# Dealing the picked keys among 32 lanes ahead of an edge sweep of 38 slots, adding groups a slot later, and loading the edges early

**Profiler page.** The page is one execution under the profiler, slowest core; times in us unless marked ns, Lnnn a source line. Parts: engine busy times, 40 slices in busy tenths (PEclk is TensorE's granted clock), DMA queues, the critical chain, the costliest instruction groups (busy, mean ns, idle before and its releaser), DMA issues. The chain is left out here.

```text
span 1819.5 us, 29529 instructions
## 1 busy us (share of the span) xinstructions
PE 1343.0 (74%) x8706; PEld 946.8 (52%) x8706; DVE 1253.5 (69%) x4027; ACT 716.9 (39%) x1360; POOL 828.3 (46%) x997
## 2 busy tenths in 40 slices
PE   4999200635899999994679999932897796987963
PEld 2667100634455555541467777732775575766751
DVE  5775599678576776753667778676775567677656
ACT  1222000100222222221566667511675575765753
POOL 2110000300555555554667776115776675766720
PEclk9999655557899999997799999965999898988986
DMA  3000200220333333346101110000223223333553
GB/s 103 1 0 0 92 0 0 70 70 13 98 92 106 101 92 110 97 99 132 30 25 34 31 27 23 0 15 7 38 49 83 59 56 109 78 77 94 71 56 144
DMA packets 123244, 108.35 MB, mean 60 GB/s; under 512 B 18347, under 2 KB 108633, under 8 KB 120730
## 3 DMA queue, kind: packets, MB, share of 16 engines
q1 hardware_dynamic: 84158, 65.61, 11.5%
q0 software_dynamic: 19776, 21.83, 8.9%
q10 hardware_dynamic: 19228, 19.91, 3.9%
HBM read 69.94 MB, written 37.36 MB: 59 GB/s over the span
## 5 line engine op out<-in xcount | busy, mean ns | idle before, releaser
L1602 POOL DMA_INDIRECT gat_edge_rows<-src_table,gat_edge_sidx x336 | 341.5, 1016 | 144.6 <-issue 106.3
L519 POOL DMA_INDIRECT mix_xs<-x_table,mix_from_i x152 | 152.2, 1001 | 41.5 <-issue 36.6
L614 ACT ACTIVATE mix_S<-mix_ps 128x512 f32<-128x512 f32 (+1 forms) x109 | 64.9, 596 | 220.7 <-PE mix_ps L557 214.0
L1718 PEld LDWEIGHTS gat_psum_psY<-graph_w,gat_edge_H 128*128 128x128 f32 x1024 | 142.1, 215 | 12.1 <-issue 9.6
L1718 PE MATMUL gat_psum_psY<-graph_w,gat_edge_H 128*128 128x128 f32 x1024 | 141.8, 298 | 0.0
L2027 POOL DMA_INDIRECT att_got<-y_table,att_at_i x128 | 123.6, 966 | 39.9 <-issue 39.1
L515 POOL COPY mix_from_i<-moe_fetched 128x4 int32 (+1 forms) x38 | 48.9, 1288 | 195.7 <-PE mix_psX L545 124.4
L1707 PE MATMUL gat_psum_ps<-all_xnT,graph_w 128*128 128x512 f32 x256 | 123.4, 604 | 3.9 <-ACT gat_edge_H L1629 3.9
L1727 PE MATMUL gat_psum_acc<-gat_edge_spreadv,gat_edge_LO 128*128 128x160 f32 x672 | 118.3, 323 | 8.2 <-DVE gat_sums L1797 6.1
L1686 PE MATMUL gat_psum_psT<-const_ident,gat_edge_LO 128*128 128x128 bf16 x336 | 31.2, 247 | 122.2 <-DVE gat_edge_LO L1784 122.1
L556 PE MATMUL mix_ps<-mix_xT,mix_w 128*128 128x512 f32 (+1 forms) x218 | 119.8, 632 | 0.7 <-issue 0.7
(11 more groups left out here) (491 smaller groups left out, 3270.3 us busy)
## 6 DMA issues: line engine op xcount, KB each, us to landing
y_each<-gat_edge_ys SPq DMA_DIRECT2D x64, 256.0 KB
mix_w<-in_w13T ACTq DMA_DIRECT2D x38, 341.0 KB
gat_edge_y_sum<-y_each SPq DMA_DIRECT2D x11, 1024.0 KB, 5.5
y_table<-mix_ys SPq DMA_DIRECT2D x36, 256.0 KB, 2.4
gat_edge_rows<-src_table,gat_edge_sidx POOLq DMA_INDIRECT x336
all_xnT<-y_each SPq DMA_DIRECT2D x5, 1024.0 KB, 7.0
mix_w<-in_w2T ACTq DMA_DIRECT2D x38, 128.0 KB
x_table<-moe_ln_xn SPq DMA_DIRECT2D x16, 256.0 KB, 2.3
```

Source lines behind the costliest of these rows:

```text
L519: pool.indirect_dma_start(out=xs[:, u, c, :], out_offset=None, in_=x_table, in_offset=bass.IndirectOffsetOnAxis(ap=from_i[:, u, c:c + 1], ...
L1602: pool.indirect_dma_start(out=rows[:, u, c, :], out_offset=None, in_=src_table, in_offset=bass.IndirectOffsetOnAxis(ap=sidx[:, u, c:c + 1] ...
L1718: last = mm(psY[:, t * P:(t + 1) * P], H[:, n % 2, c, t * P:(t + 1) * P], w2[:, e * FFN_CUTS + c, :], start=False, stop=(t == GT - 1 and c ...
```

**Timings so far.**

| what | before |
| --- | --- |
| time, median of 3 | 1822.24 us |
| time of the profiled execution, its span | 1821.26 us, 1819.5 us |
| busy TensorE (PE), VectorE (DVE) | 1343.0 us (74%), 1253.5 us (69%) |
| busy GpSimd (POOL), ScalarE (ACT) | 828.3 us (46%), 716.9 us (39%) |
| keys stage: first and last edge-list load issued | 197.95 us, 198.33 us |
| table stage: VectorE's first instruction; the first one of the count behind it | 1204.52 us, 1213.34 us |
| edge sweep: first and last slot's sum of the gathered attention terms (L1862) | 1252.27 us, 1756.75 us |
| granted TensorE clock over that sweep, share of full speed | 0.91 |

**Reference program.**

```python
def _L1_ffn(x, edge_index, ...):                  # B, N, D = 16, 2048, 128; 4 heads, 4 experts
    h = (x_flat @ W_gat).reshape(M, HEADS, NUM_EXPERTS)
    e = leaky_relu(a_src[src] + a_dst[dst], 0.2)  # src, dst: edges and one loop per node
    ee = jnp.exp(e - e_max[dst])
    denom = segment_sum(ee, dst)
    alpha = ee / (denom[dst] + 1e-16)
    agg = segment_sum(h[src] * alpha[:, :, None], dst) + b_gat
    scores = layernorm(agg).reshape(M, HEADS, NUM_EXPERTS).mean(1)
    topk_s, topk_i = jax.lax.top_k(scores, 2)
    w = softmax(topk_s)
    out = zeros_like(x)
    for ei in range(NUM_EXPERTS):
        g = where(topk_i == ei, w, 0.0).sum(-1)
        out = out + g[..., None] * (gelu(x @ W1[ei] + b1[ei]) @ W2[ei] + b2[ei])
    return out
x = x + _L1_ffn(x, edge_index, ...)
```

**Change tried.** The edge lists are loaded by one transfer, queued behind the inputs of the first stage, instead of by two at the head of the keys stage. In the table stage each lane's 512 picked keys are dealt out among the 32 lanes of its group: VectorE transposes 32x32 squares, the result goes to HBM twice side by side, comes back with a skewed stride in four loads, and is transposed again. A window of the sweep has 9 slots in place of 10, so the sweep has 38, and the two single-unit slots of a window become double ones. A group is scaled by ScalarE in one slot and added by VectorE in the next; its loads and stores are placed by slot, and 10 groups in place of 11 are summed in the sweep.

```diff
@@ -700,6 +700,7 @@
                 for dst, src in ((W_linT, A["W_linT"]), (W_valT, A["W_valT"]), (W_outT, A["W_outT"])):
                     eng.dma_start(dst[:], src).then_inc(s_weights, 16)
                 eng.dma_start(x_rows[:, X_FIRST:], x_in[:, X_FIRST:]).then_inc(s_x, 16)
+                eng.dma_start(lists, A["edge_index"].rearrange("a (p i) -> p a i", p=P).bitcast(F32)).then_inc(s_lists, 16)
                 eng.wait_ge(s_load, 16 * (4 + HEADS))
                 eng.wait_ge(s_first, 16)
                 eng.wait_ge(s_weights, 48)
...
@@ -1155,13 +1156,14 @@
-        src, dst = sp.sb("src", [P, LANE], I32), sp.sb("dst", [P, LANE], I32)
-        part, tile = (scratch[:, i * LANE:(i + 1) * LANE].bitcast(I32) for i in range(2))
+        src, dst = (lists[:, i, :].bitcast(I32) for i in range(2))
+        scratch = sp.sb("scratch", [P, 2, LANE], I32)
+        part, tile = (scratch[:, i, :] for i in range(2))
...
@@ -1172,13 +1174,10 @@
             def _(eng):
-                eng.dma_start(src[:], edges[0]).then_inc(s_load, 16)
-                eng.dma_start(dst[:], edges[1]).then_inc(s_load, 16)
                 eng.dma_start(router[:], A["router_wT"]).then_inc(s_router, 16)
                 tally.start(eng)
 
...
@@ -1204,13 +1203,13 @@
-                dve.wait_ge(s_load, 32)
+                dve.wait_ge(s_lists, 16)
...
@@ -1332,19 +1331,19 @@
 FFN_UNITS = WT // GT * GAT_EXPERTS
-FFN_PLAN = ((0, 1), (2, 3), (4, 5), (6,), (7, 8), (9, 10), (11, 12), (13, 14), (15,), ())
+FFN_PLAN = ((0, 1), (2, 3), (4, 5), (6, 7), (8, 9), (10, 11), (12, 13), (14, 15), ())
 FFN_END = len(FFN_PLAN) - 1
 assert sum(FFN_PLAN, ()) == tuple(range(FFN_UNITS))
 BIAS_ROWS = 65
 STEP_TILES, SEEN = 2, 8
-STEP_OF = (0, 0, 1, 2, 3, 4, 4, 5, 6, 7)
+STEP_OF = (0, 0, 1, 2, 3, 4, 5, 6, 7)
...
 PADDED = BEFORE + TILES + SEEN - STEP_TILES
-assert len(FFN_PLAN) == ROUND and ROUND % 2 == 0 and LEAD == 2 and sorted(set(STEP_OF)) == list(range(STEPS_ROUND))
+assert len(FFN_PLAN) == ROUND and LEAD % 2 == 0 and LEAD == 2 and sorted(set(STEP_OF)) == list(range(STEPS_ROUND))
 assert STEP_OF[-2] != STEP_OF[-1] and STEPS_ROUND % 2 == 0 and SEEN == 4 * STEP_TILES and STEPS_ALL < 64
...
@@ -1355,16 +1354,17 @@
+        self.at = ROUND * (w - 1) + i
         self.w, self.i = w, i
-        self.u = i % 2
-        self.turn = ROUND // 2 * w - (ROUND // 2 - LEAD // 2) + i // 2
-        self.count = ROUND * w - (ROUND - LEAD) + i
-        self.step = STEPS_ROUND * w - (STEPS_ROUND - LEAD) + self.local(i)
-        self.bank = self.local(i) % 2
-        self.first, self.last = self.local(i) != self.local(i - 1), self.local(i) != self.local(i + 1)
-
-    def local(self, i):
-        return STEP_OF[i % ROUND] + STEPS_ROUND * (i // ROUND)
+        self.count = self.at + LEAD
+        self.u, self.turn = self.count % 2, self.count // 2
+        self.step = self.step_at(self.at)
+        self.bank = self.step % 2
+        self.first, self.last = self.step != self.step_at(self.at - 1), self.step != self.step_at(self.at + 1)
+
+    @staticmethod
+    def step_at(at):
+        return STEP_OF[at % ROUND] + STEPS_ROUND * (at // ROUND) + LEAD
...
@@ -1375,9 +1375,25 @@
-SUM_SLOTS = (7, 8, 9)
-SUMMED = (WINDOWS - 2) * GROUPS_WINDOW + len(SUM_SLOTS)
+SUM_FIRST = 7
 Y_SUMS = 3
+ALL_SLOTS = WINDOWS * ROUND
+
+
+def weigh_at(g):
+
+
+    return ROUND * (g // GROUPS_WINDOW + 1) + SUM_FIRST + g % GROUPS_WINDOW
+
+
+def fetch_at(g):
+
+
+    stored = ROUND * (g // GROUPS_WINDOW + 1)
+    return stored if g < Y_SUMS else max(stored, weigh_at(g - Y_SUMS) + 2)
+
+
+SUMMED = sum(weigh_at(g) < ALL_SLOTS for g in range(TILES // GT))
...
@@ -1552,7 +1562,16 @@
+            def kept_in(i):
+
+
+                units = FFN_PLAN[i - 1] if i else ()
+                return [n - 1 for n in units if n > 0] + ([FFN_UNITS - 1] if i == FFN_END else [])
+
             def load(g):
+                eng.wait_ge(s_based, 1)
+                for b in range(2):
+                    eng.wait_ge(s_stored[b], 16 * ((g // GROUPS_WINDOW + 1) * FFN_UNITS // 2 + 1))
                 if g >= Y_SUMS:
                     eng.wait_ge(s_out[g % Y_SUMS], 16 * (g // Y_SUMS))
                 eng.dma_start(y_sum[:, g % Y_SUMS], y_each[:, g * GT:(g + 1) * GT]).then_inc(s_y[g % Y_SUMS], 16)
@@ -1561,29 +1580,17 @@
                 eng.wait_ge(s_done, g + 1)
                 eng.dma_start(out_rows[:, g], y_sum[:, g % Y_SUMS, :, 0, :]).then_inc(s_out[g % Y_SUMS], 16)
 
-            for w in range(1, WINDOWS + 1):
-                first = (w - 2) * GROUPS_WINDOW
-                if w == 2:
-                    eng.wait_ge(s_based, 1)
-                if w >= 2:
-                    for b in range(2):
-                        eng.wait_ge(s_stored[b], 16 * ((w - 1) * FFN_UNITS // 2 + 1))
-                    load(first)
-                    load(first + 1)
-                for n in range(FFN_UNITS):
-                    store(w, n)
-                    if n == 1 and w >= 3:
-                        give(first - 1)
-                    if n == 3 and w >= 2:
-                        load(first + 2)
-                    if n == 11 and w >= 2:
-                        give(first)
-                    if n == 13 and w >= 2:
-                        give(first + 1)
-                        if w < WINDOWS:
-                            load(first + 3)
-                if w >= 2:
-                    give(first + 2)
+            for at in range(ALL_SLOTS + 1):
+                w, i = at // ROUND + 1, at % ROUND
+                for g in range(SUMMED):
+                    if fetch_at(g) == at:
+                        load(g)
+                if at < ALL_SLOTS:
+                    for n in kept_in(i):
+                        store(w, n)
+                g = group_at(at - 1)
+                if g is not None:
+                    give(g)
             for b in range(2):
...
@@ -1657,7 +1664,7 @@
-                g = group_at(slot, i)
+                g = group_at(slot.at)
...
@@ -1890,7 +1897,7 @@
-                g = group_at(slot, i)
+                g = group_at(slot.at - 1)
...
@@ -1902,6 +1909,9 @@
+            g = group_at(ALL_SLOTS - 1)
+            if g is not None:
+                add_group(g)
...
@@ -2550,9 +2566,24 @@
+            s_turned, s_kept, s_dealt = (s2.sem(n) for n in ("turned", "kept", "dealt"))
+            turned, dealt = s2.sb("turned", [P, PICKED]), s2.sb("dealt", [P, PICKED])
+            lanes = nc.dram_tensor("lanes", [P * DEAL_ROW + SQUARE], F32, kind="Internal").ap()
+            squares = lambda ap: ap.rearrange("p (b k) -> p b k", k=SQUARE)
             with nc.Block() as block:
                 @block.sync
                 def _(eng):
+                    eng.wait_ge(s_turned, 1)
+                    rows = lanes[0:P * DEAL_ROW].rearrange("(p b k) -> p b k", p=P, k=2 * SQUARE)
+                    for half in range(2):
+                        eng.dma_start(rows[:, :, half * SQUARE:(half + 1) * SQUARE], squares(turned[:])).then_inc(s_kept, 16)
+                    eng.wait_ge(s_kept, 32)
+                    for a in range(P // SQUARE):
+                        first = a * SQUARE * DEAL_ROW
+                        skewed = lanes[first:first + SQUARE * (DEAL_ROW + 1)].rearrange("(i x) -> i x", x=DEAL_ROW + 1)
+                        eng.dma_start(squares(dealt[a * SQUARE:(a + 1) * SQUARE, :]),
+                                      skewed[:, 0:DEAL_ROW].rearrange("i (b k) -> i b k", k=2 * SQUARE)[:, :, 0:SQUARE]
+                                      ).then_inc(s_dealt, 16)
                     eng.wait_ge(s_packed, 1)
                     eng.dma_start(src_table.rearrange("(b p c) f -> p b c f", p=P, c=GT),
...
@@ -2570,6 +2601,8 @@
                     v = nc.vector
+                    left = picked[:].rearrange("p s i -> p (s i)")
+                    v.transpose(turned[:], left).then_inc(s_turned, 1)
                     v.tensor_copy(src_rows[:], node[:, :, 0:W]).then_inc(s_packed, 1)
                     v.tensor_reduce(most[:], node[:, :, HEAD_COLS:W].rearrange("p t h -> p h t"), AX, ALU.max).then_inc(s_most, 1)
...
@@ -2595,7 +2628,8 @@
                     v.tensor_copy(parts[2], a_left[:, 1])
-
+                    dve.wait_ge(s_dealt, 16 * (P // SQUARE))
+                    v.transpose(left, dealt[:])
...
@@ -2745,8 +2779,9 @@
-        edge_attention_stage(nc, k, X, A, x4, rows(A["x"]), s_x)
-        xnT = sp.sb("xnT", [C, TOKENS])
+        xnT, s_lists = sp.sb("xnT", [C, TOKENS]), sp.sem("lists")
+        lists = xnT[:].rearrange("p (a i) -> p a i", a=2)
+        edge_attention_stage(nc, k, X, A, x4, rows(A["x"]), s_x, lists, s_lists)
...
```

More of the change, by code:

```diff
@@ L657, in _, with edge_attention_stage @@
             tally.read(dve)
-def edge_attention_stage(nc, k, X, A, x_rows, x_in, s_x):
+def edge_attention_stage(nc, k, X, A, x_rows, x_in, s_x, lists, s_lists):
     EDGES, HEADS, DH = 256, 4, 32
@@ L1155, in sieve_far, with edge_keys_stage @@
         link.mark(v.memset(x, 0.0))
```

(34 more changed lines are left out.)

**Forecast.** Three stretches were taken to set the end: keys stage, source-table stage and edge sweep (lock-step of GpSimd gathers, VectorE, ScalarE, TensorE). Edges -11, deal +6, sweep -55, tail +4 sum to -56: about 1766 us, range 1738 to 1793.

**After the run.** Change in run time: -3.8%.

The changed kernel took 1752.18 us (median of 8 runs, 1749.2 to 1754.54) against 1821.11 us before (8 runs, 1818.55 to 1825.47): a ratio of 0.9619, 95% interval 0.9606 to 0.9632, or 69 us less.

A forecast was written before the change was run, and what follows sets the result against it.

The forecast's parts named there:

- Early edges: Head of the keys stage: VectorE's 11.3 us of standing for the edge list goes, as the list is already there; -11 us.
- The deal: Table stage: transposes, stores and skewed loads in series make some 12 us in a stage of about 9; +6 us.
- The four slots: Edge sweep: four slots go, but their expert units lengthen single-unit slots; 25 to 30 us saved rather than 42.
- The deferral: Edge sweep: adding a group one slot after scaling removes most of VectorE's 43.8 us waits for ScalarE; 25 to 30 us saved.
- The tail: Behind the sweep: one more group is summed there, with 3.0 us of store waits per group; +4 us.
- The feared other side: Sweep and deal: two-unit slots run at 13.5 us, not 12.3, and the deal outweighs early edges; about 1828 us; slower 0.04.

**Why the prediction held, and which of its terms were mis-sized.**

The change made the kernel 69 us faster (1821.11 to 1752.18 us, ratio 0.9619). 56 us were forecast: 1766 us, in a range of 1738 to 1793 that holds the measured time. The main cause is the edge sweep, worth 64 us with what it pushes into the stages behind it. About half comes from its four slots fewer, about half from adding a group one slot after its scaling. This was found by putting parts back into the changed kernel: with the four slots back it took 0.9797 of the time before, with the add back in the scaling's slot 0.9770, with both 0.9971. A difference of two such ratios is open by about 0.002, or 4 us.

Early edges, forecast -11: held. The step was that VectorE's 11.3 us of standing for the edge list would vanish whole, as nothing else was behind it. The first instruction on the edges starts at 199.83 us instead of 211.21, 11.4 us earlier, and the same distance is still there at the table stage (1192.05 against 1204.52, of which 1.1 us belong to something else). The 4 MB load lands in 23.0 us at the head of the program, where the DMA engines stand almost still from then on.

The deal, forecast +6: held. The table stage and the count behind it last 40.1 us instead of 34.7, and the kernel with only the early edges and the deal was 0.9971 of the time before, 5 us faster, where -11.4 and +5.4 make -6. For the transposes and the transfers in series some 12 us had been put; they took 10.7 (1192.05 to 1202.71), and other work of the stage runs beneath them. The two stores of 256 KB landed after a median of 4.1 us, the four loads after 2.2. By the Trainium skill, "DMA: Bandwidth & Descriptors", Specifications, pieces below 512 B miss line rate. Here the pieces have 128 B, and the trace agrees in direction, as a 256 KB store of another stage in rows of 512 B lands after 2.5 us; but the two stores of the deal were in flight together, so the pieces alone are not shown to be the reason.

The four slots, forecast 25 to 30 us instead of the full 42: this term was too small. The step that failed was that a single-unit slot made double becomes longer. In the first window, the slot that had one unit before and has two after took 10.4 us and takes 10.6, and ten slots took 106.2 us (1273.27 to 1379.45) where nine take 95.3 (1266.31 to 1361.58), a full slot of 10.9 us less. Over the whole sweep, from first to last slot, putting the four slots back cost 40.0 us (426.2 to 466.2), or 42.4 with the add in the scaling's slot (459.1 to 501.5): the full 42 that the forecast had marked down. Behind the last slot 5.4 to 6.4 us are lost again, 2.5 to 3.0 of them in the last stage, which has one group more and a term of its own below. In measured time the slots are worth 32 to 37 us with all of that counted.

What paces a slot is GpSimd. It starts a gather every 1.25 us, 0.95 busy and 0.3 between two, and eight of them nearly fill the slot. The forecast read GpSimd as busy for 341.5 of the sweep's 504.5 us and left out these gaps, which come to 103.8 us. With them it was taken up for 445 us before the change, and is for 401 of 426.2 after. TensorE was forecast to be left busy about 0.9 of the time; it is 0.88 (374.5 of 426.2), as its busy time fell too, by 39 us.

The deferral, forecast 25 to 30 us: its size held (27 to 32 us), the mechanism held in the main, and the reason for counting less than the whole did not. That reason was that ScalarE is nearly full in the slots with groups. It wasn't: in four of them before the change (1471.01 to 1532.58) it was busy for 37.4 of 61.6 us, and waited 12.7 of the rest for TensorE's expert products. That the marked-down size came out right is in part luck: between first and last slot the deferral gives 32.9 to 35.3 us, and loses 3 to 4 behind the last slot, where the last group's add now comes later. The mechanism is longer than the wait of VectorE for ScalarE that was priced. With the add in the scaling's slot that wait came back as 49.9 us, and behind it stand the next slot's exponential, TensorE's next transposes (4.0 us of idle TensorE in one slot) and GpSimd's next gathers, which wait 36.6 us for VectorE's weights against 1.8 in the changed kernel.

The forecast also left out the clock. Over four slots in a row that add a group the kernel with the add put back took 64.8 us at a granted clock of 0.87; the changed one took 50.6 at 0.97, and TensorE was busy for 43.2 us instead of 48.1 with about as many matmuls. Before the change the pattern shows in single rows, the 16 matmuls of one expert product just ahead of a slot with such a wait and just behind it:

```profile
1726.29 1.95 PE L1718 MATMUL gat_psum_psY<-graph_w,gat_edge_H 128*128 128x128 f32 x16
...
1740.55 1.03 PE L1686 MATMUL gat_psum_psT<-const_ident,gat_edge_LO 128*128 128x128 bf16 x8 [4.00 <-DVE gat_edge_LO L1784]
...
1741.81 3.62 PE L1718 MATMUL gat_psum_psY<-graph_w,gat_edge_H 128*128 128x128 f32 x16
```

After 4.0 us of idle the product took 3.62 us instead of 1.95, at a granted clock of 0.50 instead of 1.00, the two levels of 1.2 and 2.4 GHz. The Trainium skill, "TensorE: Matmul & The Clock Gate", Part 1, states that the array runs at half rate when it has lately been too little busy; the trace agrees. How much of the deferral's gain is clock and how much is the shorter chain is not shown. What is measured is how much less TensorE was busy: 4.9 of the 14.3 us in those four slots, and over the whole sweep 19.3 us (393.8 to 374.5, with 3080 and 3055 matmuls on record) where the sweep got 32.9 shorter.

The tail, forecast +4: right in sign, too large. The last stage sums six groups instead of five and lasts 25.1 us instead of 22.7, so a group costs it 2.4 us. The row that gave 3.0 us per group is the store queue's wait for VectorE's next sum, and these sums come 2.4 to 3.2 us apart; what the forecast added above 3.0 had no source.

The feared other side, denser slots at 13.5 us, didn't come: a slot takes 11.5 us, and 12.3 before. And the deal, which by itself costs 5.4 us, is what allows 38 slots: without it the kernel ran 21 sweeps instead of one and took 11782 us. Taken alone it looks like a loss, and it carries the 32 to 37 us of the slots.

**What to carry to other kernels.**

Find what paces one iteration in its lightest form before pricing the removal of an iteration, and count an engine's short gaps between instructions with its busy time. If the pace is set by a chain which doesn't care how full the iteration is (here eight gathers of 1.25 us), the work of a removed one can move into its neighbours as long as the other engines have room, and the removal is worth nearly its full length (here 10.0 to 10.6 us a slot, less some 6 us for all four behind the loop). Where two engines take turns within an iteration, let the second use the first's result one iteration later; the gain is the chain that gets shorter, with a higher granted clock where TensorE stands still less (0.97 instead of 0.87 over four slots here). Where lanes carry random loads in lock-step, evening them out for a few us can buy a smaller fixed number of iterations, and the price of missing that number (here a repeated sweep of 501 us) belongs in the sum.

**What had not been expected of the hardware.**

A slot with two expert units was no slower than one with a single unit (10.6 and 10.4 us). The granted clock of the sweep rose from 0.91 to 0.94 by a change that removed no matmul of the experts, and the mean of the 1024 matmuls of the second expert product fell from 298 to 279 ns. It went with the deferral more than with the slots: with the add in the scaling's slot the sweep had 0.90, with 42 slots and with 38, and with the add a slot later 0.92 and 0.94. GpSimd, busy for only 68% of the sweep before, left little time for more gathers: each one came with a gap of 0.3 us.
